# Flamingo layers on one core: output product of the wide attention in fp16 halves, token mix moved into weights, bias as one pass in the sorted experts

**Trace summary.** One profiled execution on the slowest core, in us unless ns is written; L12 is line 12 of the kernel. 1 busy time (PEld: TensorE's weight loads), 2 busy tenths in 40 slices (PEclk: granted clock), 3 DMA queues, 4 the chain that ended last, 5 costly groups with the idle time before them and its releaser, 6 DMA issues. The chain is left out here.

```text
span 1828.5 us, 49945 instructions
## 1 busy us (share of the span) xinstructions
PE 1477.2 (81%) x17632; PEld 1032.8 (56%) x17647; DVE 1176.0 (64%) x2748; ACT 1159.1 (63%) x2275; POOL 959.1 (52%) x918
## 2 busy tenths in 40 slices
PE   3689897599985999659869999999866599945886
PEld 2356565355543666435448888888622366634664
DVE  5476765677774778566667777777545577756332
ACT  3367677455554999657667777777553499962332
POOL 3367677144443988625454444444402488964553
PEclk7799997699996999669979999999976799956999
DMA  5312120000003333010000000000002333131110
GB/s 150 82 51 73 50 72 12 6 1 1 1 15 85 86 83 88 2 47 1 1 5 3 3 3 3 3 3 3 2 7 110 94 94 99 36 93 34 42 53 14
DMA packets 75665, 73.57 MB, mean 40 GB/s; under 512 B 10580, under 2 KB 69434, under 8 KB 75204
## 3 DMA queue, kind: packets, MB, share of 16 engines
q1 hardware_dynamic: 72340, 64.50, 12.3%
q0 software_dynamic: 3120, 6.30, 1.2%
HBM read 40.23 MB, written 25.62 MB: 36 GB/s over the span
## 5 line engine op out<-in xcount | busy, mean ns | idle before, releaser
L1199 POOL TENSOR_TENSOR work<-work 128x512 f16<-128x512 f32 x384 | 435.0, 1159 | 151.9 <-ACT work L1037 134.6
L1111 DVE TENSOR_REDUCE work<-bank 128x4 f16<-128x512 f32 x384 | 257.4, 690 | 66.3 <-PE bank L956 64.0
L1036 ACT ACTIVATE work<-bank 128x512 f16<-128x512 f32 x384 | 243.4, 634 | 86.3 <-PE bank L968 80.2
L1037 ACT ACTIVATE work<-bank 128x512 f32<-128x512 f32 x384 | 244.6, 637 | 0.0
L771 POOL TENSOR_TENSOR work<-work 128x512 f16<-128x512 f32 x128 | 147.5, 1158 | 177.3 <-ACT work L638 176.1
L1619 POOL TENSOR_TENSOR work<-work 128x512 f16<-128x512 f32 x112 | 129.7, 1160 | 189.0 <-ACT work L1613 187.9
L1557 PE MATMUL bank<-xnT,stacks 128*128 128x512 f16 x744 | 189.4, 384 | 6.7 <-DVE work L1631 3.9
L956 PE MATMUL bank<-stacks 128*128 128x512 f16 x384 | 149.9, 393 | 31.1 <-DMA stacks<-in_k_rows 21.1
L983 PE MATMUL bank<-stacks,work 128*128 128x9 f16 x1536 | 152.7, 168 | 8.1 <-POOL work L1199 6.3
L968 PE MATMUL bank<-work,stacks 128*128 128x128 f16 x1536 | 151.3, 222 | 1.1 <-ACT work L1037 0.4
L985 PE MATMUL bank<-stacks,work 128*128 128x9 f16 x1536 | 151.6, 168 | 0.0
(11 more groups left out here) (278 smaller groups left out, 3886.3 us busy)
## 6 DMA issues: line engine op xcount, KB each, us to landing
heads<-work SPq DMA_DIRECT2D x144, 128.0 KB, 2.4
stacks<-heads SPq DMA_DIRECT2D x192, 96.0 KB
work<-ctxT SPq DMA_DIRECT2D x24, 256.0 KB, 3.6
X<-in_x SPq DMA_DIRECT2D x4, 512.0 KB, 6.7
stacks<-in_ctx SPq DMA_DIRECT2D x4, 512.0 KB, 6.3
W_ffn<-in_F_up SPq DMA_DIRECT2D x1, 2048.0 KB, 7.3
W_ffn<-in_F_down SPq DMA_DIRECT2D x1, 2048.0 KB, 11.7
rows<-X SPq DMA_DIRECT2D x1, 2048.0 KB, 8.7
```

The costliest lines, as they stand in the source:

```text
L1036: act.activation(Phi[:, quad, :], ps[:], ACT.Exp, scale=scale)
L1037: act.activation(P32[:, quad, :], ps[:], ACT.Exp, scale=scale).then_inc(s["exp_done"], 1)
L1111: dve.tensor_reduce(dst, PS[quad % 2][:].rearrange("p (h k) -> p h k", h=4), AX, ALU.max).then_inc(s["max_done"], 1)
L1199: pool.tensor_tensor(Plo[:, quad, :], P32[:, quad, :], Phi[:, quad, :], ALU.subtract).then_inc(s["plo_pool"], 1)
```

**Timings so far.**

| | before |
|---|---|
| median of 3 runs | 1831.55 us (1830.43 to 1832.23) |
| the profiled execution | 1830.33 us, span 1828.5 us |
| granted TensorE clock, mean | 0.887 |
| PE busy | 1477.2 us (81%) |
| PEld busy | 1032.8 us (56%) |
| DVE busy | 1176.0 us (64%) |
| ACT busy | 1159.1 us (63%) |
| POOL busy | 959.1 us (52%) |

**Computes.**

```python
x = x + jnp.tanh(g_xattn[0]) * _L0_xattn_ref(_layernorm(x, axis=-1), ctx_1024, ctx_1024, ...)
x = x + jnp.tanh(g_ffn[0]) * _L0_ffn_ref(_layernorm(x, axis=-1), ...)
x = x + jnp.tanh(g_xattn[1]) * _L1_xattn_ref(_layernorm(x, axis=-1), ctx_1024, ctx_1024, ...)
x = x + jnp.tanh(g_ffn[1]) * _L1_ffn_ref(_layernorm(x, axis=-1), ...)
x = x + jnp.tanh(g_xattn[2]) * _L2_xattn_ref(_layernorm(x, axis=-1), ctx_1024, ...)
x = x + jnp.tanh(g_ffn[2]) * _L2_ffn_ref(_layernorm(x, axis=-1), ...)
x = x + jnp.tanh(g_xattn[3]) * _L3_xattn_ref(_layernorm(x, axis=-1), ctx_1024, ctx_1024, ...)
x = x + jnp.tanh(g_ffn[3]) * _L3_ffn_ref(_layernorm(x, axis=-1), ...)
```

```python
# L2 attention: 16 heads of 64, inner width 1024 (the "wide" attention)
xn = _layernorm(x, ln_gamma, ln_beta)
q = (xn @ w_q).reshape(B, SQ, NUM_HEADS, DIM_HEAD)
k, v = jnp.split(context @ w_kv, 2, axis=-1)
attn = jax.nn.softmax(jnp.einsum('bqhd,bkhd->bhqk', q * SCALE, k), axis=-1)
out = jnp.einsum('bhqk,bkhd->bqhd', attn, v).reshape(B, SQ, INNER)
return (out @ w_out + b_out) * jnp.tanh(gate[0])

# L2 feed-forward: the token mix
x_prev = jnp.concatenate([jnp.zeros((B, 1, C), x.dtype), x[:, :-1, :]], axis=1)
xr = mu_r * x + (1.0 - mu_r) * x_prev
xk = mu_k * x + (1.0 - mu_k) * x_prev
r = jax.nn.sigmoid(jnp.einsum('btc,dc->btd', xr, W_r))
k = jnp.einsum('btc,dc->btd', xk, W_k)
out = r * jnp.einsum('btc,dc->btd', jnp.square(jax.nn.relu(k)), W_v)

# L3 feed-forward: one expert of 8 for each token
h = jax.nn.gelu(xf @ W1[ei] + b1[ei], approximate=False)
y = h @ W2[ei] + b2[ei]
```

**Change tried.** In the wide attention the output product becomes three fp16 products: ScalarE stores the high half of the turned output, VectorE (`low_out`) subtracts it to get the low half, and the weights are split ahead of the stage like the others. The gate is applied in VectorE's addition to X. The values of two half batches are projected together in each even step, and the ring of banks has 18 turns for two steps, 10 in the even and 8 in the odd one; the transposed scores come ahead of the key projection, on TensorE and ScalarE.

In the token mix GpSimd multiplies the weights by mu and by 1 - mu ahead of the stage. TensorE multiplies each by the activations, the second by those of the token before, written one column on. The steps are unrolled, and ReLU and square no longer lag a step.

In the sorted experts the bias comes first, as one pass of 512 columns, and the twelve products add to it.

```diff
@@ -472,13 +471,14 @@
             return 0 <= p < NPAIR
 
 
-        USERS = (("s0", "s1", "k", "mt", "q", "v", "p0", "p1", "ot"), ("s0", "s1", "k", "q", "v", "p0", "p1", "ot", "yt"))
-        LAG = {"s0": 0, "s1": 0, "k": -AHEAD, "q": -AHEAD, "v": 0, "p0": PV, "p1": PV, "ot": TURN, "mt": MAX_T, "yt": OUT}
+        USERS = ("s0", "s1", "k", "mt", "q", "v", "w", "p0", "p1", "ot"), ("s0", "s1", "k", "q", "p0", "p1", "ot", "yt")
+        LAG = {"s0": 0, "s1": 0, "k": -AHEAD, "q": -AHEAD, "v": 0, "w": -1, "p0": PV, "p1": PV, "ot": TURN, "mt": MAX_T, "yt": OUT}
+        ORDER = [(i, user) for i in range(2) for user in USERS[i]]
         RING = (0, 1, 4, 5, 6, 7)
 
         def turn_of(user, p):
             t = p + LAG[user]
-            return 9 * t + USERS[t % 2].index(user)
+            return 18 * (t // 2) + ORDER.index((t % 2, user))
 
         def bank(user, p):
             return PS[RING[turn_of(user, p) % 6]]
...
@@ -487,13 +487,12 @@
 
             n = turn_of(user, p) - 6
             while n >= -9 * AHEAD:
-                t, i = divmod(n, 9)
-                one = USERS[t % 2][i]
-                q = t - LAG[one]
+                odd, one = ORDER[n % 18]
+                q = 2 * (n // 18) + odd - LAG[one]
                 if ok(q):
                     return {"s0": ("max_done", 2 * q + 1), "s1": ("max_done", 2 * q + 2), "k": ("lo_kq", 2 * q + 1),
-                            "q": ("lo_kq", 2 * q + 2), "v": ("lo_v", q + 1), "p0": ("o_done", 2 * q + 1), "p1": ("o_done", 2 * q + 2),
...
@@ -596,10 +595,12 @@
                 last.then_inc(s["ot_ready"], 1)
 
             def project_out(b):
-                pe.wait_ge(s["ot_stored"], 2 * b + 2)
+                pe.wait_ge(s["lo_ot"], 2 * b + 2)
                 ps = free("yt", 2 * b + 1)
                 for c in range(nchunk):
-                    last = pe.matmul(ps[:, 0:128], oT[:, b % 2, c, :], wo[:, c, :], start=(c == 0), stop=(c == nchunk - 1))
+                    for i, (x, y) in enumerate(((0, 0), (0, 1), (1, 0))):
+                        last = pe.matmul(ps[:, 0:128], oT[:, b % 2, x, c, :], w16["wo"][:, y, 128 * c:128 * c + 128],
+                                         start=(c == 0 and i == 0), stop=(c == nchunk - 1 and i == 2))
                 last.then_inc(s["yt_ready"], 1)
 
             pe.wait_ge(w_loaded, w_count)
@@ -610,16 +611,17 @@
             for t in STEPS_OF:
                 if ok(t):
                     scores(t)
+                if ok(t - ST):
+                    scoresT(t - ST)
                 if ok(t + AHEAD):
                     project("k", t + AHEAD)
                 if t % 2 == 0 and ok(t - MAX_T):
                     turn_max((t - MAX_T) // 2)
-                if ok(t - ST):
-                    scoresT(t - ST)
                 if ok(t + AHEAD):
                     project("q", t + AHEAD)
-                if ok(t):
+                if t % 2 == 0 and ok(t):
                     project_values(t)
+                    project_values(t + 1)
                 if ok(t - PV):
...
@@ -652,14 +654,14 @@
                 b, i = divmod(p, 2)
                 act.wait_ge(s["v_ready"], p + 1)
                 wait(act, s["pv_done"], 2 * (p - 7))
-                src = bank("v", p)[:].rearrange("p (h d) -> p h d", d=dh)
+                src = bank("vw"[p % 2], p)[:].rearrange("p (h d) -> p h d", d=dh)
                 act.activation(V[b % 4][:, 0, 8 * i:8 * i + 8, 0:dh], src, ACT.Copy, scale=1.0 / W_SCALE).then_inc(s["hi_v"], 1)
 
             def store_out(p):
                 b, i = divmod(p, 2)
...
                 wait(act, s["yt_ready"], b - 1)
-                act.copy(oT[:, b % 2, 4 * i:4 * i + 4, :], bank("ot", p)[:].rearrange("p (c t) -> p c t", c=4)).then_inc(s["ot_stored"], 1)
+                act.copy(oT[:, b % 2, 0, 4 * i:4 * i + 4, :], bank("ot", p)[:].rearrange("p (c t) -> p c t", c=4)).then_inc(s["ot_stored"], 1)
 
             def stage(g):
                 wait(act, s["v_ready"], 4 * (g - 1))
...
@@ -671,18 +673,19 @@
             act.wait_ge(s["row_ready"], 1)
             act.copy(bias_row, PS[2][:, 0:128]).then_inc(s["row_set"], 1)
             for t in STEPS_OF:
-                if ok(t + AHEAD):
-                    high("k", t + AHEAD)
-                if t % 2 == 0 and ok(t - MAX_T):
-                    store_max((t - MAX_T) // 2)
                 if ok(t - ST):
                     exps(2 * (t - ST))
                 if ok(t + AHEAD):
+                    high("k", t + AHEAD)
                     high("q", t + AHEAD)
-                if ok(t):
+                if t % 2 == 0 and ok(t - MAX_T):
+                    store_max((t - MAX_T) // 2)
+                if t % 2 == 0 and ok(t):
                     high_values(t)
                 if ok(t - ST):
                     exps(2 * (t - ST) + 1)
+                if t % 2 == 0 and ok(t):
+                    high_values(t + 1)
                 if ok(t - TURN):
                     store_out(t - TURN)
                 if t % 4 == 0 and (t + 4) // 4 < NG:
...
@@ -728,10 +731,17 @@
                 dve.tensor_tensor(dst, ps[:, :, 0:dh], rec[:, n % 2, :].unsqueeze(2).to_broadcast([128, 4, dh]),
                                   ALU.mult).then_inc(s["o_done"], 1)
 
+            def low_out(p):
+                b, i = divmod(p, 2)
+                dve.wait_ge(s["ot_stored"], p + 1)
+                hi, lo = (oT[:, b % 2, x, 4 * i:4 * i + 4, :] for x in range(2))
+                dve.tensor_tensor(lo, bank("ot", p)[:].rearrange("p (c t) -> p c t", c=4), hi, ALU.subtract).then_inc(s["lo_ot"], 1)
+
             def add(b):
                 dve.wait_ge(s["yt_ready"], b + 1)
                 dve.wait_ge(s["x_biased"], b // 4 + 1)
-                dve.tensor_tensor(X[:, b, :], X[:, b, :], bank("yt", 2 * b + 1)[:, 0:128], ALU.add).then_inc(s["x_done"], 1)
+                dve.scalar_tensor_tensor(X[:, b, :], bank("yt", 2 * b + 1)[:, 0:128], cols[:, l, 6:7], X[:, b, :],
+                                         ALU.mult, ALU.add).then_inc(s["x_done"], 1)
                 dve.wait_ge(s["x_done"], b + 1)
                 dve.bn_stats(stats[:, b, :], X[:, b, :])
 
...
@@ -753,11 +763,14 @@
                 if ok(t + AHEAD):
                     low("k", t + AHEAD)
                     low("q", t + AHEAD)
-                if ok(t):
+                if t % 2 == 0 and ok(t):
                     low_values(t)
+                    low_values(t + 1)
                 if ok(t - PV):
                     normalise(2 * (t - PV))
                     normalise(2 * (t - PV) + 1)
+                if ok(t - TURN):
+                    low_out(t - TURN)
 
         def gpsimd(pool):
             def stage_low(g):
...
@@ -1243,13 +1256,13 @@
 
     def stacks_tail_take():
 
-        W_ffn.restart(W_ffn.size - 2 * 8 * 128 * 4)
-        return W_ffn.take([2, 8, 128], F32)
+        W_ffn.restart(W_ffn.size - 2 * 2 * 8 * 128 * 2)
+        return W_ffn.take([2, 2, 8, 128], FP16)
 
     def att_halves():
 
         W_ffn.restart(8 * 1024)
-        return {n: W_ffn.take([2, 1024], FP16) for n in ("wq", "wk", "wv")}
+        return {n: W_ffn.take([2, 1024], FP16) for n in ("wq", "wk", "wv", "wo")}
 
     def split_att_weights():
         h = att_halves()
...
@@ -1268,7 +1281,7 @@
                 dve.scalar_tensor_tensor(h[n][:, 1, :], w[n], W_SCALE, h[n][:, 0, :], ALU.mult, ALU.subtract).then_inc(att_w_lo, 1)
 
             dve.wait_ge(scale_ready[2], 2)
-            dve.tensor_scalar(w["wo"], w["wo"], cols[:, 2, 6:7], None, ALU.mult).then_inc(att_w_lo, 1)
+            dve.tensor_scalar(cols[:, 2, 6:7], cols[:, 2, 6:7], 1.0 / W_SCALE, None, ALU.mult).then_inc(att_w_lo, 1)
         return dict(scalar=scalar, vector=vector)
 
 
...
@@ -1317,6 +1330,7 @@
         if l == 2:
             w = {n: W_ffn.take([D], F32) for n in ("wr", "wk", "wv")}
             w["mu"] = W_ffn.take([4], F32)
+            w["mixed"] = W_ffn.take([2, 2, D], F32)
             loads = [(w[n], A[f"F2_{n}"]) for n in ("wr", "wk", "wv")] + [(w["mu"][:, 0:2], A["F2_mu"])]
             return w, loads
...
                 wait(pe, act_done, i - 1)
+                pe.matmul(PS[i % 2][:].rearrange("p (c t) -> p c t", c=4), tab["b1T"][0:96, :],
+                          bias_rows[0:96, bass.ds(4 * expert[i], 4)].unsqueeze(2).to_broadcast([96, 4, 128]),
+                          start=True, stop=False, skip_group_check=True)
                 for c in range(4):
                     dst = PS[i % 2][:, 128 * c:128 * c + 128]
-                    for k, (a, x) in enumerate(((0, 0), (0, 1), (1, 0))):
-                        pe.matmul(dst, halves["up"][:, a, bass.ds(F * expert[i] + 128 * c, 128)], xT16[:, i % 3, x, :],
-                                  start=(k == 0), stop=False)
-                    last = pe.matmul(dst, tab["b1T"][0:96, :], bias_rows[0:96, bass.ds(4 * expert[i] + c, 1)].to_broadcast([96, 128]),
-                                     start=False, stop=True)
+                    for a, x in ((0, 0), (0, 1), (1, 0)):
```

(133 more changed lines are left out.)

**Estimate beforehand.** TensorE was taken to bound the wide attention and sorted experts, handovers the token mix. Gains of 7 + 10 + 14 = 31 us from 1831.5 gave 1800; the prediction was 1801 us, range 1787 to 1817.

**After the run.** Change in run time: -2.5%.

The kernel takes 1786.37 us (median of 4 runs, 1784.23 to 1788.03) where before took 1831.37 (median of 4): a ratio of 0.9754, 95% interval 0.9737 to 0.9771. It is 45 us faster.

The account below looks back on a forecast made before the run.

Parts of the forecast that it names:

- 7 in the wide attention: Wide attention: three fp16 products at 215 ns replace an fp32 product of 250 ns, 9 us off TensorE; 7 us gained.
- 10 in the token mix: Token mix: handovers set the pace; TensorE then has 45 us, about 52 with filling and draining, against 62; 10 us gained.
- 14 in the sorted experts: Sorted experts: TensorE's stream sets the pace; one bias pass for four saves 0.35 us a block, 14 us over 39.
- the price of TensorE's work: TensorE: an fp16 product at 72 ns in the wide attention; the token mix at 45 us at full clock.
- the weight that is split ahead of the stage: Ahead of the wide attention: ScalarE splits one more weight, costing about 1 us.
- VectorE at 90%: Wide attention: 64 subtractions of 685 ns add 44 us, bringing VectorE from 77% to about 90% busy.
- The new step order removes no work: Wide attention: the new step order and the doubled value products were said to remove no work.
- The condition that I set: Token mix: the 10 us gain holds if the denser work keeps TensorE's clock up.
- The strongest way to a slower kernel: VectorE holds banks, 0.5 us a step over 64; token mix at half clock takes 90 us; about 1850; slower: 0.06.

**Why the forecast had the direction right and the size wrong.**

The forecast was 31 us in three terms: 7 in the wide attention, 10 in the token mix, 14 in the sorted experts. The time fell by 45 us, from 1831.37 to 1786.37. The main cause of that outcome is that TensorE's own stream was the limit or part of it in all three stages and got shorter or denser in each: in the profiled executions 10.8 us came by the end of the wide attention, 16.9 us from the token mix, 13.7 us from the sorted experts and 0.9 between, 42.3 in all. The token mix gave 6.9 us more than its term, the wide attention 3.8 more, the sorted experts 0.3 less. The step that failed is the price of TensorE's work: in the token mix it was put at 45 us at full clock and is 38, since the low clock was taken off its busy time at the mean of the stage; in the wide attention a small fp16 product was put at 72 ns and costs 60.

**Sorted experts: the sum right, its parts not.** The step was that a block's twelve products take 0.86 us, the four bias passes with their weight loads and addressing about 0.8 us of a 3.71 us block, that one wide pass takes 0.3 to 0.5, and that nothing else in the block is near full. A block came down by 0.34 us on average, from 3.64 to 3.30, the stage by 13.7 us against 14 forecast. But the twelve products take 1.04 us to the start of the next one, which leaves 0.66 of the 1.70 for the four passes, and the wide pass takes 0.23. Both kinds of pass were priced too high, and the errors all but cancelled: that the sum came out was in part luck. With the bias in four passes again, placed ahead of the products, the kernel took 1799.84 us, 13.5 more, and a block 3.64 us as before: it is the number of passes that costs, not their place.

**Wide attention: the mechanism right, the price of a product mis-sized.** The step priced a fp16 product of 128 columns at 72 ns, the busy time of the projections divided by their count, and had the output product go from 250 to 215 ns a piece, 9 us in all. That busy time counts the tail behind each short run: a run of twelve is busy 0.84 us, and the next one starts 0.68 us after it. From the start of a run to the start of what follows, 8 fp32 products take 1.88 us and 24 fp16 ones 1.44, which is 235 against 3 x 60 = 180 ns, or 14 us in 32 batches. The Trainium skill, page "TensorE: Matmul & The Clock Gate", section "Wait — 56ns, not 53.3ns?", has 55.6 ns from start to start for 128 columns at the full clock and 215.7 for 512; the trace agrees, with 56 ns inside the run of 24 and 216 in the value projections. The 60 hold the change to the next kind of product too. With only the output product changed in this stage (the order of steps as before, the other two stages changed) it took 363.6 us instead of 377.7, and the kernel 1785.86. I took 1 us off for the weight that is split ahead of the stage; the first score began 2.8 us later in the profiled execution, and over the eight traces about 1.5 us later on average where the weight is split.

**VectorE at 90%: right, and harmless.** I had 44 us more on VectorE bring it to 90%. It went to 89.98 of 100 us. In the kernel with the old order of steps and the fp16 product it stood at 90.89 and TensorE was still busy 99.69: the subtraction's result is needed only a step later, and a busy share of 90% is no wait. Whether VectorE stands behind the small waits that the new order leaves is open.

**"The new step order removes no work": true of the work, not of the time.** With the fp32 product kept and the new order in, two steps took 11.274 us instead of 11.406, and the stage 370.5 instead of 377.7: the order keeps 64-row products together and saves 0.39 us of switches in two steps, gives most of it back in waits, and fills the pipeline about 3 us sooner. With the fp16 product the waits take back all of it, and the kernel is no faster for the order, 1786.37 us against 1785.86 without it. One of the waits was TensorE's for GpSimd, 0.78 us from one product's start to the next in every fourth step; letting GpSimd make the low halves of the next inputs only after those of the exponentials took it away and two steps went from 11.079 to 10.942 us. The whole kernel took 1782.67 us then, a gain that the noise doesn't clear.

**Token mix: right that the handovers set the pace, too timid on the rest.** The step had TensorE take 45 us at full clock after the change, and the stage 52 with filling and draining, against about 62: 10 us gained, where the stage gave 16.9. From the first product to the last statistics the stage took 45.7 us, against 60.5, and 2.1 us more came ahead of the first product, which no longer waits for a mixed group. The 45 was built by scaling busy time with the mean clock, 36.55 x 0.80 = 29 us for 24 products and 32 turns, and 1 us for each of 16 new products. A product takes 0.86 us from start to start in the trace after; 40 of them and 32 turns of 0.11 us make 38 us. So the old work was 5 us too high: the mean clock of 0.80 counts idle time, while the busy time fell more on the low clock (worked out from the trace, the 36.55 us weighted by the clock at each moment are 26 us), and the other 2 us are tails. The new products were priced 0.14 us too high, 2 us. The condition that I set, that denser work keeps the clock up, held but for the first products, which ran at the low one up to 1329.76: the granted clock was 1.00 from 1330 us to 1350 us.

**What the handovers cost was in part the clock.** Before, TensorE stood idle 2.4 to 3.8 us a group and after most of these waits its products took 1.87 us instead of 0.85, at granted clocks of 0.67 to 0.80 in those groups, which is a mix of its levels of 1.2 and 2.4 GHz; since the chain through the three engines ran through TensorE, such groups took 8.1 to 9.6 us, and those whose products ran at full clock 5.3 to 7.0. With two idle products a group added to the kernel before, and nothing else changed, the stage fell from 79.7 to 73.1 us and the kernel from 1830.27 to 1824.65, with a granted clock of 1.00 in every stretch but one from 1338 us on. Unrolling the loop alone gave 3.4 us of the stage. The fall of the clock agrees with the Trainium skill, page "TensorE: Matmul & The Clock Gate", section "Loop structure matters more than you think", by which long waits between matmuls make the next ones run at the lower clock; the waits here were for VectorE, and one of 2.42 us was followed by it while one of 3.24 was not. What remains of the 16.9 us, about 7, I put down to the shorter chain, which no run shows by itself.

**The strongest way to a slower kernel** was that VectorE holds banks, 32 us over the stage, and that the token mix, now longest on TensorE, stays at half clock, 28 us more, with 14 kept from the sorted experts. That sum comes to 1878 us and not to the 1850 that I gave. The traces speak against both halves: TensorE was busy 97.38 of 100 us in the wide attention, and in the token mix the new work is what ended the idle time that had lowered the clock.

**What to carry to other kernels.**

Price a product by the time from its start to the next start inside one run in the timeline, not by busy time over count, and never scale busy time by the mean clock. Where an engine waits in a chain and its clock falls with it, work moved onto that engine can cost less than nothing: look at the granted clock of each group first. And when two changes meet in one stage, each may gain alone and both together no more than one (7.2 and 14.1 us alone, 13.6 together in the wide attention), so the gain of each has to be measured beside the other.

**What the runs showed of the hardware.**

- Sixteen fp32 products of 512 columns that nobody reads, added where TensorE waited, made the kernel 5.6 us faster (1830.27 to 1824.65): the granted clock, 0.67 to 0.80 in the slow groups before, was 1.00 from 1338 us on in every stretch but one (0.81).
- Eight 64-row products held TensorE 0.33 or 0.44 us, step by step in turn, when a 128-row product followed and 0.23 us when 64-row ones did.
- A bias pass of 128 columns with its own weights and a looked-up column cost 0.125 us in a run of four (0.50 us), a single one of 512 columns 0.23 us; the columns are the same 512.
- The busy time of twelve 128-column fp16 products was 0.84 us where the next run started after 0.68, so busy time over count gave 72 ns for what takes 56 to 60.
